# A transformer block's first batch: the order of ScalarE's and VectorE's setup work, and who sends the column transfers

**Profiler page.** One profiled execution on the slowest core, in us unless ns is written; L12 is line 12 of the kernel. 1 busy time (PEld: TensorE's weight loads), 2 busy tenths in 40 slices (PEclk: granted clock), 3 DMA queues, 4 the chain that ended last, 5 costly groups with the idle time before them and its releaser, 6 DMA issues.

```text
span 530.7 us, 11868 instructions
## 1 busy us (share of the span) xinstructions
PE 492.0 (93%) x4448; PEld 463.9 (87%) x4448; DVE 371.1 (70%) x956; ACT 340.8 (64%) x926; POOL 185.0 (35%) x177
## 2 busy tenths in 40 slices
PE   3977898999999999999999999999999888799997
PEld 3966897899999999999999999999998777799996
DVE  5775447877987798778878886887788898732220
ACT  3454577876768667775777587767766767444431
POOL 3903624613362255316432632363146452000000
PEclk9979699999999999999999999999999999799999
DMA  8725021003100300030012002100210200000000
GB/s 227 116 34 136 2 33 30 1 3 45 17 2 1 59 4 2 6 55 1 2 16 46 2 2 32 30 2 2 33 29 16 91 2 1 1 11 21 31 30 31
DMA packets 14163, 15.99 MB, mean 30 GB/s; under 512 B 7581, under 2 KB 11876, under 8 KB 13892
## 3 DMA queue, kind: packets, MB, share of 16 engines
q1 hardware_dynamic: 13962, 15.17, 14.5%
q10 hardware_dynamic: 144, 0.07, 0.1%
HBM read 7.36 MB, written 2.36 MB: 18 GB/s over the span
## 4 chain that ended last, share of the span: by engine, by line
PE 72%; DVE 12%; ACT 5%; SPq 4%; issue 3%; POOL 2%; DMA 1%; DVEq 0%; POOLq 0%
PE bank L989 19%; PE bank L1044 10%; PE bank L1018 8%; PE bank L1008 7%; PE bank L1174 6%; PE bank L1115 6%; PE bank L1038 5%; PE bank L1031 4%; PE bank L1033 3%; PE bank L1032 3%; DVE OT L634 3%; DVE negmax L830 2%; ACT P L668 2%; DVE PT_lo L175 2%; SPq L428 2%
## 5 line engine op out<-in xcount | busy, mean ns | idle before, releaser
L508 POOL TENSOR_TENSOR P<-P,rden 128x512 f32<-128x512 f32 x96 | 98.9, 1042 | 228.5 <-DVE rden L835 228.5
L668 ACT ACTIVATE P<-bank,negmax 128x256 f32<-128x256 f32 x192 | 89.2, 471 | 11.3 <-DVE negmax L830 10.1
L677 ACT ACTIVATE PT_hi<-bank 128x512 fp32r<-128x512 f32 x96 | 57.4, 598 | 57.0 <-PE bank L1018 56.8
L634 DVE TENSOR_TENSOR OT<-bank,OT 64x225 f32<-64x225 f32 (+2 forms) x224 | 84.7, 378 | 5.4 <-PE bank L1038 0.5
L830 DVE TENSOR_REDUCE negmax<-bank 128x2 f32<-128x512 f32 x96 | 61.6, 683 | 18.1 <-PE bank L1008 18.0
L1018 PE MATMUL bank<-ident,P 128*128 128x128 f32 x384 | 62.2, 285 | 11.2 <-DVE PT_lo L175 9.8
L175 DVE TENSOR_TENSOR PT_lo<-bank,PT_hi 128x512 fp32r<-128x512 f32 x96 | 65.3, 681 | 9.7 <-ACT PT_hi L677 9.3
L1044 PE MATMUL bank<-q_hi,key_hi 128*34 128x90 f32 (+3 forms) x272 | 60.7, 251 | 3.7 <-DVE k_lo L593 2.9
L1031 PE MATMUL bank<-PT_hi,V_hi 128*128 128x256 f32 x192 | 61.7, 321 | 1.6 <-ACT OT L686 0.3
L1018 PEld LDWEIGHTS bank<-ident,P 128*128 128x128 f32 x384 | 42.3, 143 | 21.9 <-issue 10.7
L1044 PE MATMUL bank<-q_lo,key_hi 128*34 128x90 f32 (+3 forms) x272 | 61.2, 252 | 0.0
(11 more groups left out here) (110 smaller groups left out, 1240.9 us busy)
## 6 DMA issues: line engine op xcount, KB each, us to landing
rel_whole<-rel_stage SPq DMA_DIRECT2D x32, 96.0 KB, 3.4
rel_whole<-rel_stage SPq DMA_DIRECT2D x32, 90.0 KB, 2.9
out<-OT SPq DMA_DIRECT2D x8, 192.0 KB, 2.0
raw_sb<-in_qkw SPq DMA_DIRECT2D x3, 384.0 KB, 7.7
raw_sb<-in_qkw SPq DMA_DIRECT2D x6, 192.0 KB, 7.6
val_raw<-in_val_rel SPq DMA_DIRECT2D x3, 264.0 KB, 5.7
pw_sb<-in_proj_w SPq DMA_DIRECT2D x1, 576.0 KB, 4.5
rel_whole<-in_w SPq DMA_DIRECT2D x1, 576.0 KB, 4.3
```

Of the source, the lines that this page charges most:

```text
L508: pool.tensor_tensor(P[h % 3][:], P[h % 3][:], rden[:, h % 4, :].unsqueeze(2).to_broadcast([128, TC, S]), ALU.mult).then_inc(probs_scaled, 1)
L634: ins = eng.tensor_tensor(dst, src, dst, ALU.add)
L668: ins = act.activation(P[h % 3][:, t, :], score_bank[h % 2][:, t * S:t * S + S], ACT.Exp, bias=negmax[:, h % 4, t:t + 1], accum_out=den[:, ...
```

**Timings so far.**

- time, median of 3 runs: 532.9 us (532.02 to 532.97)
- the profiled execution: time, span: 532.53 us, 530.7 us
- PE busy: 492.0 us, 93% of the span
- DVE, ACT, POOL busy: 371.1, 340.8, 185.0 us
- chain that ended last: PE 72%, DVE 12%, ACT 5%, SPq 4%, issue 3%, POOL 2%, DMA 1%

**Reference program.**

```python
h = embedding[tokens] * sqrt(192) + positional_encoding          # [8, 256, 192]
x = layernorm(h)
q, k, v = (x @ qkv_w.T).reshape(8, 256, 3, 12, 64).transpose(2, 0, 3, 1, 4)
attn = einsum('bhqd,bhkd->bhqk', q, k) * scale
r_p_k = tab_kv[iv] + tab_kh[ih]                                  # [256, 256, 64]
attn = softmax(attn + einsum('bhqd,qkd->bhqk', q, r_p_k) * scale)
out = einsum('bhqk,bhkd->bhqd', attn, v)
out = out + einsum('bhqk,qkd->bhqd', attn, tab_vv[iv] + tab_vh[ih])
h = h + out.transpose(0, 2, 1, 3).reshape(8, 256, 768) @ proj_w.T + proj_b
h = h + gelu(layernorm(h) @ in_weight.T + in_bias) @ out_weight.T
```

**Change tried.** Five things move, all of them in the first batch's front. (1) ACT splits the relative key table (`key_hi`) after the tiles of step 1, not of step 0; it takes the square root of all batches' variances and loads the exponential's table after step 7, not step 3; it splits the value table after step 10, not step 5. (2) DVE adds the embeddings in pairs behind steps 0, 2 and 3, not 0, 1 and 2, aggregates the moments after step 4, not 2; of the token-0 constants it makes the keys' at the head of step 2 and the values' after step 5, both at the head of step 1 before; the normalisation of batch 1 comes after step 7, the value table's low part after step 10. (3) TensorE does five embeddings before x, one behind step 0 and two behind step 1. (4) Batch 0's four column transfers are issued by ACT after step 7, and SyncE (SP) issues its late loads right behind the eight row transfers. (5) `AHEAD` is 1, so step 1's tiles of batch 0 (q1 and q2 of batch 1) come after the first scores. The order of early buffers in SBUF changes with it.

```diff
-AHEAD = 2
+AHEAD = 1
...
-        first_embeddings = range(2)
-        embeddings_behind = {0: (2, 3), 1: (4, 5), 2: (6, 7)}
+        first_embeddings, first_added = range(5), range(2)
+        embeddings_behind, added_behind = {0: (5,), 1: (6, 7)}, {0: (2, 3), 2: (4, 5), 3: (6, 7)}
...
+        def place_rows(eng, b):
+            eng.wait_ge(moved["a"], b.at(TILES["a"], TILES["a"]))
+            for lo, hi in ((0, SIXTEEN), (SIXTEEN, ROWS)):
+                for quadrant in range(4):
+                    e, r = quadrant // 2, REL * quadrant
+                    eng.dma_start(rel_whole[r + lo:r + hi, :, :],
+                                  a_stage[ROWS * e + lo:ROWS * e + hi, :, :]).then_inc(front_dma, 16)
+        def place_columns(eng, b):
+            eng.wait_ge(moved["b"], b.at(TILES["b"], TILES["b"]))
+            for quadrant in range(4):
+                e, r = quadrant // 2, REL * quadrant + ROWS
+                eng.dma_start(rel_whole[r:r + SIDE, :, :],
+                              b_stage[SIDE * e:SIDE * e + SIDE, :, :]).then_inc(front_dma, 16)
...
-            place_front(Batch(0))
+            place_rows(sp, Batch(0))
             load_late()
             for k in range(1, B):
-                place_front(Batch(k))
+                wait(sp, rel_ready, THIRDS * k)
+                place_rows(sp, Batch(k))
+                place_columns(sp, Batch(k))
...
                 if step == 0:
                     for n in range(3, len(chunks)):
                         split(n)
+                if step == 1:
                     act.wait_ge(ld_rel, 16 * 4)
                     act.activation(key_hi[:], key_raw[:], ACT.Copy).then_inc(key_split, 1)
...
-                if step == 3:
+                if step == 7:
+                    place_columns(act, Batch(0))
                     std(1)
                     act.activation(unused[:], eps_sb[:], ACT.Exp)
-                if step == 5:
+                if step == 10:
                     act.wait_ge(ld_val, 48)
                     act.activation(val_sb[:], val_raw, ACT.Copy).then_inc(val_split, 1)
...
-            for c in first_embeddings:
+            for c in first_added:
                 embed(c)
...
-                if step == 1:
+                if step == 2:
                     dve.wait_ge(ld_t0, 16 * 3)
                     dve.tensor_tensor(key_t0s[:], ...).then_inc(t0_ready, 1)
+                    dve.wait_ge(t0_ready, 1)
+                side(tl)
+                for c in added_behind.get(step, ()):
+                    embed(c)
+                if step == 4:
+                    aggregate(1)
+                if step == 5:
                     dve.tensor_tensor(val_t0s[:], ...).then_inc(t0_ready, 1)
...
                     high_low(dve, of_heads[REL:REL + 1], every, of_heads[0:1]).then_inc(t0_ready, 1)
-                side(tl)
-                for c in embeddings_behind.get(step, ()):
-                    embed(c)
-                if step == 2:
-                    aggregate(1)
-                if step == 6:
+                if step == 7:
                     invert_std(1)
                     normalise(Batch(1), filled["x"], hn_ready)
-                if step == 7:
+                if step == 10:
                     dve.wait_ge(val_split, 1)
                     high_low(dve, val_sb[REL:2 * REL], ...).then_inc(val_split, 1)
```

More of the change, by code:

```diff
@@ L230, in build @@
             val_raw = sb_early("val_raw", [3 * REL, (NGRP + 1) * DH])
[L231 to L236, removed]
             pe_sb = sb_early("pe_sb", [128, TC, D])
@@ L239, in build @@
             val_t0s = sb_early("val_t0s", [1, DH])
+            key_raw = sb_early("key_raw", [128, A_COLS + B_COLS])
+            hot_sb = sb_early("hot_sb", [128, TC, REL])
+            key_hot_raw = sb_early("key_hot_raw", [128, S])
+            tok_sb = sb_early("tok_sb", [VOCAB, NTOK], I32)
+            onehot = sb_early("onehot", [VOCAB, NTOK])
+            etab_sb = sb_early("etab_sb", [VOCAB, D])
         raw = [raw_sb[:, c * CHUNK:c * CHUNK + CHUNK] for c in range(6)]
```

**Outcome.** Change in run time: -0.47%.

The change makes the kernel faster: 529.65 us (528.57 to 530.75, 4 runs) against 532.82 us (532.02 to 532.97, 4 runs) on the same chip, a ratio of 0.9953 with a 95% interval of 0.9933 to 0.9973. That is 3.2 us saved, where 6.7 had been forecast; the interval holds 1.4 to 3.6 us.

The account below looks back on a forecast made before the run. TensorE bounds the later batches, but the first waits for a chain of staging, twelve transfers and GpSimd's splits; 7.7 saved less 1 given back makes 6.7 us, so 526.2 us, between 523.0 and 530.0.

Parts of the forecast that it names:

- The placement: First batch's row and column transfers: now overlapping, columns landed by 39.5 to 41 us instead of 47.86; 7 to 8.4 us.
- The staging: First batch's row tiles: last one filled near 28.5 us, staged near 29.3; first row transfer was at 36.10, 6.8 us saved.
- What is given back: Value table's split just ahead of the first maxima, root behind ACT's four issues, x of batch 1 late: 1 us lost.
- The two q tiles no longer done ahead: They fall between first and second scores, where TensorE was idle 2.71 us, and so cost little.
- The sum: First batch's front: 7.7 - 1 = 6.7 us saved, reaching the end nearly whole.
- the start of the scores: First batch's scores on TensorE, at 50.57 us before the change: claimed 6.7 us earlier.

**Why the prediction was wrong, and where it was right.**

Right was the place and the direction. The kernel is bound by TensorE later on, and a shift of the first batch's front reaches the end nearly whole: the third weighing of the values moves from 69.99 to 66.62 us, 3.37 us, and the median time falls by 3.2 us, from 532.8 to 529.65.

The main cause of the gain is the order of the setup work on ACT and VectorE in the first batch. It sends the first row transfer at 31.36 us instead of 36.10, 4.7 us earlier. With that order put back, and ACT sending the columns and one step ahead kept, the kernel took 533.31 us, 1.0014 of the time before (0.9999 to 1.0029): nothing is left. The traces show how: VectorE's first q_lo starts at 19.29 us and not behind the constants at 24.22, and TensorE's wait for VectorE's k_lo ahead of the last row tiles is 0.6 us, where it was 2.9 with the aggregation and two more embeddings in front. TensorE's part of the order, five embeddings ahead of x, is no part of the gain: with them back in their old places the kernel took 529.23 us. Which of ACT's and VectorE's moves gives how much was not separated. The shorter lead (one step's tiles ahead of the first scores, not two) has a share as well: with two steps ahead and all else kept the kernel took 531.76 us, 0.9979 of the time before (0.9956 to 1.0002), which is not clear of no gain at all. The trace puts that share at 0.9 us, the medians at 2.1.

What failed, step by step:

- The placement. The prediction had the columns land at 39.5 to 41 us, because ACT and SyncE issue side by side, and took 7 to 8.4 us for it, the earlier staging included. They landed at 44.34, so it was worth 3.5 us: this is the term that was mis-sized. Of the 4.1 us by which they missed the middle of the forecast, 3.2 lie ahead of the transfers: the rows were staged 2.0 us late (next point), and the three column tiles took 4.4 us after them, at the pace of TensorE's matmuls (4.3 before the change), not 3.1, so they were staged at 35.7 us, not 32.5. The last 0.9 is the landing. The prediction had named the late weight loads and allowed 3 to 4.5 us after the end of the issues; it took 4.6. The last transfer needed 5.43 us from its issue to landing instead of 3.09, since SyncE, done with the rows, issued those loads from 36.44 to 39.86. With the columns back on SyncE ahead of the loads they landed at 42.49, the last in 3.15 us, and the kernel took 528.26 us, 0.9905 of the time before (0.9875 to 0.9934), against 0.9953 (0.9933 to 0.9973) for the change. So sending them from ACT was no gain but a loss, of about 1.6 us at the third weighing. With ACT as sender and the loads held, the longest landing was 3.7 us and the time 527.94 us. The Trainium skill, DMA: Bandwidth & Descriptors, section "Issuing engines are not separate DMA queues", says that transfers started by ScalarE, SyncE or GpSimd run on the same 16 DMA engines and interleave. The traces agree: with both senders at work the landing was 5.43 us, with one after the other 3.15.
- The staging. The last row tile was to be staged near 29.3 us, 6.8 us saved; it was staged at 31.3, 4.7 saved. The prediction left out that TensorE now does five embeddings ahead of x, 6.77 us of matmuls up to 13.37 us, and turns x there instead of at 11.35; all projections follow from it. With TensorE's embeddings in the old places x was turned at 11.57 us and the rows went out 1.0 us earlier, about half of what is missing. The time did not follow (529.23 us): the last column then took 5.93 us to land, and TensorE's granted clock from 56 to 62 us was 0.72, not 1.00.
- What is given back. The prediction took 1 us for the value table's split and for the late root and x of batch 1. The price is 2.1 us on GpSimd, and of a kind that it did not have: the split's low part on VectorE, 2.93 us from 46.18, doesn't delay VectorE's own maxima first of all, but stretches GpSimd's multiplication that runs beside it from 1.04 to 3.15 us, on the path. With that low part made for one of its 33 groups only, the multiplication took 1.04 us and the kernel 527.64 us, 0.9914 of the time before (0.9889 to 0.9939). The Trainium skill, SBUF — State Buffer, section "SBUF: two separate sides", says that VectorE with two SBUF inputs and GpSimd reading SBUF exclude each other for a whole instruction, the one that starts first going ahead. The trace agrees: VectorE ends at 49.11 us, and GpSimd's 3.15 us end at 50.01, 0.9 us later, about the length of one such multiplication. The root, at 39.77 us behind ACT's four issues, was not on the chain of the changed kernel. With the loads held it was: there the first probabilities came 1.4 us earlier and the third weighing only 0.14.
- The two q tiles no longer done ahead were to cost little. They cost nothing, and doing them later is worth 0.9 us: with two steps ahead the third weighing stood at 67.56 us and not 66.62 (the trace gives this size; the intervals of the two times overlap).
- The sum left out a return of 2.0 us. The first scaled probabilities come only 1.4 us earlier than before, the third weighing 3.37. In the kernel before, TensorE ran this stretch, 56 to 62 us, at a granted clock of 0.50, the level of 1.2 GHz, after waiting for more than half of 50 to 56 us; in the changed kernel the stretch is granted 1.00, 2.4 GHz, and the lower level falls on 44 to 50 us, beside GpSimd's splits. About 0.9 us of the return is the shorter lead. The rest, 1.1 us, goes with the clock: with two steps ahead the clock there was also 1.00. That the clock alone makes it was not isolated.

Taken together: 4.7 us saved at the staging of the rows and 1.1 at the columns' issue (the last one leaves at 38.91 us, not 44.77), 2.3 lost to its slower landing, 2.1 to GpSimd's stretched multiplication, 2.0 won back: 3.4 us. The forecast of 6.7 had the order of events right, two terms too favourable (the start of the scores and what is given back), and the return missing: 2.0 of the 3.4 us that were gained were not foreseen. What a held load or SyncE's columns would be worth together with a moved table split wasn't tried.

**What to carry to other kernels.**

In this kernel a second issuing engine for a group of transfers saved issue time only (the last column left 0.4 us earlier than from SyncE), and it freed the first one to send its next loads into the middle of them: look at what is queued behind the transfers, and hold it if they are on the path. A setup operation that is moved to "where its engine is idle" must also be compared with what the neighbouring engine does then: a VectorE operation with two SBUF inputs beside GpSimd on the path costs GpSimd nearly what is left of its length, here 2.1 us. And in a front made of many short waits, price each step from the earliest place that the change touches, here the turning of x, and follow each term to the end: several of the gains here were taken back a few microseconds later.

**What the runs showed of the hardware that was not expected.**

GpSimd and VectorE hold each other up both ways and for whole instructions. The same 32x2112 subtraction on VectorE took 2.35 us where GpSimd was idle (38.10 us in the kernel before), 2.93 us in the changed kernel and 3.43 us with TensorE's embeddings in the old places, each time begun while a GpSimd operation was running; GpSimd's 1.04 us multiplication took 3.06 to 3.15 us beside it in the changed kernel and in four of the variants, and ended 0.9 us after VectorE each time. Before the change, the low part of the token-0 values took 2.53 us beside GpSimd's low part of the key table (21.66 to 24.19, GpSimd until 23.77). Moved to 33.93 us, where GpSimd has nothing to do, the same operation takes 0.55 us. This was part of what released q_lo only at 24.22 us in the kernel before.

TensorE's first matmuls are slow although the profile shows the full clock as granted: from 16.4 to 20 us of the changed kernel a projection matmul of 256 columns takes 0.41 us, from 21.8 us on 0.28, with a granted clock of 1.00 in both stretches. 0.41 us is also what it takes at 45.8 us, where 0.51 is granted. So the same work costs more ahead of x: twenty embedding matmul instructions took 6.77 us at 6.6 us, eight took 1.30 us at 20.57. When the slow pace ends differs between executions: those eight took 2.10 us with the late loads held and 1.73 with the columns on SyncE, kernels whose code is the same up to there, and their row transfers went out 0.9 and 0.3 us later.

The four issues hold ACT for 4.0 us, in which it computes nothing: the square root of the variances waits until 39.77 us. With SyncE as sender of the columns it ran at 35.99.
